# A Mamba scan kernel on eight cores: when a projection and two copies are taken, and an output projection in two halves

**Profile.** How to read it: one execution, slowest core, us unless ns; L and a number is a source line. 1 busy time by engine, 2 the same in 40 slices (tenths; PEclk the granted TensorE clock), 3 DMA queues, 4 the chain that set the end, 5 groups by cost and what they waited for, 6 DMA issues and landing times.

```text
span 1276.3 us, 16564 instructions; the slowest of 8 cores (1267.0 to 1276.3 us)
## 1 busy us (share of the span) xinstructions
PE 1052.0 (82%) x4745; PEld 725.3 (57%) x4745; DVE 1143.2 (90%) x1798; ACT 1019.2 (80%) x2090; POOL 1130.3 (89%) x678
## 2 busy tenths in 40 slices
PE   8987898978888796887978697988889698797566
PEld 6554566555555664655665565656566465555454
DVE  2488998989999899999999999999989999999994
ACT  1578879787986879799898979888887988889672
POOL 0089998989998899999999999999989999999990
PEclk9989888979988799898979999998979999898779
DMA  8361705426080432507052341807044160704103
GB/s 258 127 139 45 182 1 131 121 65 158 16 200 31 105 86 54 137 10 180 1 118 72 81 124 21 188 1 181 23 88 117 40 158 1 184 1 125 59 8 103
DMA packets 73577, 119.31 MB, mean 93 GB/s; under 512 B 6957, under 2 KB 55086, under 8 KB 73230
## 3 DMA queue, kind: packets, MB, share of 16 engines
q1 hardware_dynamic: 71710, 111.46, 35.3%
q10 hardware_dynamic: 1776, 6.79, 1.8%
HBM read 108.32 MB, written 9.90 MB: 93 GB/s over the span
## 4 chain that ended last, share of the span: by engine, by line
DVE 28%; ACT 24%; PE 17%; issue 17%; POOL 11%; DMA 1%; SPq 0%; ACTq 0%; DVEq 0%; POOLq 0%
DVE banks L1203 12%; POOL dbx L1415 9%; ACT banks L940 9%; DVE hs L1203 8%; DVE hc L1214 6%; ACT hc L917 4%; PE banks L589 3%; ACT hc L905 2%; PE banks L764 2%; PE banks L567 2%; POOL hc L1426 2%; PE banks L580 2%; ACT L999 2%; ACT L998 2%; PE banks L754 1%
## 5 line engine op out<-in xcount | busy, mean ns | idle before, releaser
L1415 POOL TENSOR_TENSOR dbx<-dtx,b_all 128x774 f32<-128x774 f32 x512 | 926.5, 1843 | 55.3 <-DVE hs L1203 46.2
L1203 DVE TENSOR_TENSOR_SCAN banks<-banks,dbx 128x387 f32<-128x387 f32 x768 | 690.6, 951 | 12.0 <-ACT banks L940 10.4
L940 ACT ACTIVATE banks<-dt,w 128x387 f32<-128x387 f32 x1024 | 558.1, 583 | 79.4 <-DVE hc L1214 68.0
L764 PE MATMUL banks<-ident,hc 128*128 128x128 f32 x1664 | 257.7, 297 | 77.9 <-DVE ytr L1230 29.8
L764 PEld LDWEIGHTS banks<-ident,hc 128*128 128x128 f32 x1664 | 212.1, 153 | 141.3 <-DVE ytr L1230 36.5
L1203 DVE TENSOR_TENSOR_SCAN hs<-banks,dbx 128x387 f32<-128x387 f32 x256 | 230.1, 945 | 58.5 <-ACT banks L940 58.4
L1214 DVE TENSOR_TENSOR hc<-banks,c_all 128x256 f32<-128x256 f32 x576 | 212.2, 411 | 0.0
L567 PE MATMUL banks<-x,taps 128*128 128x392 f32 x488 | 171.0, 494 | 6.6 <-ACT x L959 5.4
L1426 POOL TENSOR_TENSOR hc<-hs,c_all 128x512 f32<-128x512 f32 x128 | 160.2, 1251 | 0.0
L754 PE MATMUL banks<-hc,ident 128*128 128x256 f32 x384 | 114.3, 432 | 17.5 <-ACT ytr L1052 14.2
L567 PEld LDWEIGHTS banks<-x,taps 128*128 128x128 f32 x488 | 91.4, 196 | 61.6 <-ACT x L959 7.2
(11 more groups left out here) (162 smaller groups left out, 978.7 us busy)
## 6 DMA issues: line engine op xcount, KB each, us to landing
b_all<-bc_scratch SPq DMA_DIRECT2D x126, 392.0 KB, 6.0
c_all<-bc_scratch SPq DMA_DIRECT2D x127, 256.0 KB, 9.7
utok<-u_image SPq DMA_DIRECT2D x16, 392.0 KB
y_scratch<-ytok SPq DMA_DIRECT2D x16, 256.0 KB, 2.2
w<-in_w SPq DMA_DIRECT2D x2, 1932.0 KB, 13.0
late<-in_x ACTq DMA_DIRECT2D x1, 1792.0 KB, 18.9
late<-u_image SPq DMA_DIRECT2D x1, 1792.0 KB, 15.5
late<-in_x ACTq DMA_DIRECT2D x1, 1344.0 KB, 21.4
```

Source lines behind the costliest of these rows:

```text
L764: ins = nc.tensor.matmul(y_ps[:, c * 128:(c + 1) * 128], hc[n % HC_RING][:, e * NEEDED + c * 128:e * NEEDED + (c + 1) * 128], ident[:, :], ...
L940: nc.scalar.activation(ps[:, state(n, e):state(n, e) + LIVE], blk(dt[t % 2], j)[:, 0:LIVE], ACT.Exp, scale=w[scan_of(t)][:, c:c + 1]).then ...
L1203: nc.vector.tensor_tensor_scan(dst, h, dbx[n % BX_RING][:, e * T:e * T + LIVE], 0.0, ALU.mult, ALU.add).then_inc(scan_done, 1)
L1415: nc.gpsimd.tensor_tensor(view(dbx[n % BX_RING], 0, live), view(dtx, j * T, [[0, 2], [1, LIVE]]), view(b_all, 2 * g * T, live), ALU.mult). ...
```

**Old kernel.**

| What | Value |
|---|---|
| Median time (range) | 1283.01 us (1281.42 to 1308.28) |
| Profiled execution | 1278.13 us, span of its slowest core 1276.3 us |
| Span of the 8 cores | 1267.0 to 1276.3 us |
| VectorE busy | 1143.2 us (90%) |
| GpSimd busy | 1130.3 us (89%) |
| TensorE busy | 1052.0 us (82%) |
| ScalarE busy | 1019.2 us (80%) |
| Scans into `hs`, waiting for ScalarE's decays | 58.4 us, 49 times |
| Scans into PSUM, waiting for the same | 10.4 us, 15 times |
| Copies of `y_ps`: VectorE (y0), ScalarE (y1, y2, y3) | x16 of 0.42 us, x48 of 0.36 us |
| One step, 659 to 731 us: VectorE, GpSimd, ScalarE busy | 69.33, 70.51, 61.98 of 72.00 us |

**Reference program.**

```python
def _mamba(u, in_w, conv_w, conv_b, xp_w, dt_w, dt_b, A_log, Dp, out_w):
    xz = u @ in_w.T                                 # 256 -> 2 * 512
    x, z = jnp.split(xz, 2, axis=-1)
    xpad = jnp.pad(x, ((0, 0), (D_CONV - 1, 0), (0, 0)))
    xc = conv_b + sum((xpad[:, k:k + L, :] * conv_w[:, k] for k in range(D_CONV)))
    x = jax.nn.silu(xc)
    xdbl = x @ xp_w.T                               # 512 -> 16 + 16 + 16
    dt = jax.nn.softplus(xdbl[..., :DT_RANK] @ dt_w.T + dt_b)
    Bm = xdbl[..., DT_RANK:DT_RANK + D_STATE]
    Cm = xdbl[..., DT_RANK + D_STATE:]
    A = -jnp.exp(A_log)
    dA = jnp.exp(dt[..., None] * A)
    dBx = (dt * x)[..., None] * Bm[:, :, None, :]
    def step(h, inp):
        a, bx, c = inp
        h = a * h + bx
        return (h, jnp.einsum('bdn,bn->bd', h, c))
    h0 = jnp.zeros((Bb, D_INNER, D_STATE), u.dtype)
    _, ys = jax.lax.scan(step, h0, (dA, dBx, Cm))   # time first
    y = jnp.swapaxes(ys, 0, 1) + x * Dp
    y = y * jax.nn.silu(z)
    return y @ out_w.T

x1 = x.reshape(b * h, w, c)
x2 = x.reshape(b * w, h, c)
y1, y2 = (_mamba(xi, ...).reshape(b, c, h, w) for xi in (x1, x2))
out = jnp.einsum('oc,bchw->bohw', cat_conv_w, jnp.concatenate([y1, y2], axis=1)) + cat_conv_b[None, :, None, None]
return out + x
```

**Modification.**

`dt2` and `dt3` are projected at TensorE's slots 15 and 16 (17 and 17 before) and taken by ScalarE at 17 and 18 (18 and 18 before). `y0` is turned back at slot 17 (13 before) and gated by VectorE behind slot 18 (slot 15 before). The copy of `y_ps` for `y1` goes from ScalarE, slot 20, to VectorE, behind slot 19. The output projection is made in two halves, one ahead of slot 20's sums and one behind them, and ScalarE takes it at slot 22 (21 before). `g3`, which is there in the first step alone, goes from slots 16 and 17 to 11 and 12. No arithmetic is changed.

```diff
--- before.py
+++ after.py
@@ -121,9 +121,9 @@
 
 SCHEDULE = {
     "x0": (0, 1), "x1": (0, 4), "c0": (2, 4), "g0": (3, 5), "h1": (4, 4), "x2": (4, 5), "c1": (5, 7), "g1": (6, 7), "y3": (7, None),
-    "c2": (7, 9), "x3": (8, 9), "z0": (8, 10), "c3": (8, 11), "z1": (8, 12), "g2": (11, 12), "z2": (12, None), "z3": (12, None),
-    "xp": (13, 15), "y0": (13, None), "dt0": (14, 16), "dt1": (14, 16), "g3": (16, 17), "dt2": (17, 18), "dt3": (17, 18),
-    "r0": (20, 20), "g4": (20, 21), "out0": (20, 21), "t0": (21, 22), "t1": (23, 24), "y1": (24, None), "h22": (25, 25),
+    "c2": (7, 9), "x3": (8, 9), "z0": (8, 10), "c3": (8, 11), "z1": (8, 12), "g2": (11, 12), "g3": (11, 12), "z2": (12, None), "z3": (12, None),
+    "xp": (13, 15), "dt0": (14, 16), "dt1": (14, 16), "dt2": (15, 17), "dt3": (16, 18), "y0": (17, None),
+    "r0": (20, 20), "g4": (20, 21), "out0": (20, 22), "t0": (21, 22), "t1": (23, 24), "y1": (24, None), "h22": (25, 25),
     "h23": (25, 26), "h24": (26, 26), "f0": (26, 28), "h26": (28, 29), "f1": (28, 30), "y2": (30, None), "h28": (31, 31),
 }
 FRONT = ("x0", "x1", "c0", "c1", "x2", "x3", "c2", "c3", "xp", "r0", "dt0", "dt1", "dt2", "dt3")
@@ -133,10 +133,12 @@
 SILU_AT = 13
 
 SOFTPLUS_AT = 19
-TAKE_Y_AT = {4: 3, 20: 1, 29: 2}
-
-DVE_COPIES_AT = 12
-GATE_AT = {8: 3, 15: 0, 22: 1, 30: 2}
+TAKE_Y_AT = {4: 3, 29: 2}
+
+DVE_COPIES_AT = {12: ("z2", "z3", "y0"), 19: ("y1",)}
+GATE_AT = {8: 3, 22: 1, 30: 2}
+
+LATE_GATE_AT = {18: 0}
 DTX_AT, LATE_DTX_AT, RESTART_AT = 31, 14, (31, 15)
 
 
@@ -642,13 +644,14 @@
                     else:
                         dt_proj(t, int(name[2]))
 
-                def out_proj(t):
-                    b = take(Item(t, "out0"))
-                    for c in range(HALVES):
-                        for j in range(DB):
-                            ins = nc.tensor.matmul(b[:, c * FEAT:(c + 1) * FEAT], sz[t % 2][:, j * NEEDED + c * 128:j * NEEDED + (c + 1) * 128],
-                                                   w[scan_of(t)][:, W_OUT + j * FEAT:W_OUT + (j + 1) * FEAT], start=(j == 0), stop=(j == DB - 1))
-                    ins.then_inc(work_ready, 1)
+                def out_proj(t, c):
+
+                    b = take(Item(t, "out0")) if c == 0 else work[Item(t, "out0").slot]
+                    for j in range(DB):
+                        ins = nc.tensor.matmul(b[:, c * FEAT:(c + 1) * FEAT], sz[t % 2][:, j * NEEDED + c * 128:j * NEEDED + (c + 1) * 128],
+                                               w[scan_of(t)][:, W_OUT + j * FEAT:W_OUT + (j + 1) * FEAT], start=(j == 0), stop=(j == DB - 1))
+                    if c == HALVES - 1:
+                        ins.then_inc(work_ready, 1)
 
                 def last_out_proj(j):
 
@@ -735,7 +738,7 @@
                     if name == "out0":
                         it = Item(t, "y3")
                         pe.wait_ge(work_free[it.slot], it.freed())
-                        out_proj(t)
+                        out_proj(t, 0)
                     else:
                         turn_back(t, int(name[1]))
 
@@ -868,6 +871,8 @@
                                 turn_back(t, int(name[1]))
                         if n >= SUMS_LAG or not first(t):
                             sums(SLOTS * t + n - SUMS_LAG)
+                        if n == SCHEDULE["out0"][0] and not first(t):
+                            out_proj(t - 1, 1)
                     if last(t):
                         last_out_proj(0)
                         last_out_proj(1)
@@ -1222,12 +1227,12 @@
                     dve.wait_ge(work_ready, it.ready())
                     nc.vector.tensor_copy(nblk(sz[t % 2], j), work[it.slot][:, 0:NEEDED]).then_inc(work_free[it.slot], 1)
 
-                def take_y0(t):
-                    dve.wait_ge(sums_done, SLOTS * t + GP)
-                    if not first(t):
-
-                        dve.wait_ge(work_ready, Item(t - 1, "y2").ready())
-                    nc.vector.tensor_copy(ytr[0][:, :], y_ps[:, 0:NEEDED]).then_inc(ytr_ready, 1)
+                def take_y(t, j):
+                    dve.wait_ge(sums_done, SLOTS * t + GP * (j + 1))
+                    if DB * t + j >= 2:
+
+                        dve.wait_ge(work_ready, Item((DB * t + j - 2) // DB, f"y{(j - 2) % DB}").ready())
+                    nc.vector.tensor_copy(ytr[j % 2][:, :], y_ps[:, 0:NEEDED]).then_inc(ytr_ready, 1)
 
                 def make_taps(j):
                     for k in range(j * DCONV, (j + 1) * DCONV):
@@ -1349,18 +1354,20 @@
                         scan(SLOTS * t + n)
                         if n in GATE_AT:
                             j = GATE_AT[n]
-                            if j == 0:
-                                dve.wait_ge(z_silu, t + 1)
                             if j < DB - 1:
                                 gate(t, j)
                             elif not first(t):
                                 gate(t - 1, j)
                         if weigher(n) == "dve":
                             weigh(SLOTS * t + n)
-                        if n == DVE_COPIES_AT:
-                            take_z(t, 2)
-                            take_z(t, 3)
-                            take_y0(t)
+                        for name in DVE_COPIES_AT.get(n, ()):
+                            if name[0] == "z":
+                                take_z(t, int(name[1]))
+                            else:
+                                take_y(t, int(name[1]))
+                        if n in LATE_GATE_AT:
+                            dve.wait_ge(z_silu, t + 1)
+                            gate(t, LATE_GATE_AT[n])
                         if t == 4 and n == 5:
                             negate_a(1)
                         if t == 4 and n == 5:
```

**After the run.** The edit cost 1.3% of the run time.

The changed kernel took 1299.21 us in the median (1296.19 to 1317.14, 5 runs), beside 1286.51 us of the kernel before on the same chip. The ratio is 1.0127, with a 95% interval of 1.0099 to 1.0154: 1.3% slower. (The ratio leaves out disturbed runs, as the 1317.14 us, and so it is not the quotient of the two medians.)

A forecast was written before the change was run, and what follows sets the result against it. VectorE's scans, held up in places by ScalarE's decays, were taken to bound each step. About 0.5 us saved a step over 15 steps, 7 to 8 us of 1283, gave 1275.5 us, 8 times in 10 between 1263 and 1287.

The forecast's parts named there:

- What bounds the step: Within a step, VectorE's scans set the time, held up in a few places by ScalarE's decays.
- the wait at slot 20: VectorE's 0.89 us wait at slot 20 in the step shown, said to stand behind ScalarE's softplus.
- The softplus about 0.55 us earlier: ScalarE: table load about 0.43 us earlier, slots 16 to 18 also released earlier; slot 20's decays expected about 0.55 us earlier.
- Two gains: One dt copy a slot earlier on ScalarE (0.43 us); VectorE, without slot 15's gate, reaches slots 16 to 18 0.33 us earlier.
- The copy of y1 on VectorE, 0.35 us a step: VectorE copies y1 behind slot 19, about 0.35 us more work, leaving little idle time of the 0.89 us.
- A wait of 0.8 us at the gate of slot 22: TensorE's y1 turn ends some 0.3 us later while VectorE comes 0.5 us earlier: a new wait of about 0.8 us.
- What is gained at slot 20 carries through slot 27: Slot 20 starts about 0.5 us earlier; ScalarE's chain to slot 27 hangs on slot 22's scan, not its gate.
- the 1.23 us wait at slot 27: VectorE's wait at slot 27 in the step shown, expected to absorb the new wait at slot 22's gate.
- The way to a slower kernel: Softplus no earlier and gate's wait not absorbed: 0.35 us and 0.8 us add in 16 steps, about 1301 us; over 2% slower 0.04.

**Why the prediction was wrong.**

**The main cause.** The kernel became 1.27% slower because y0's turn back was moved from TensorE's slot 13 to slot 17. TensorE then had less to do in slots 14 and 15, while ScalarE was copying the rows that the dt projections need (busy share 0.95 and 0.73 before, 0.70 and 0.59 after). Its clock was at the lower level (1.2 GHz) in slot 16 in 93% of the steps (23% before) and in slots 17 and 18 in all of them (23% and 17% before), and dt2 and dt3 were projected in that time: their mean matmul took 801 and 910 ns over 112 steps, against 610 and 550 before. dt3 ended 1.44 us later behind the scan of slot 12 (16.20 against 14.76 us), and the softplus, and with it the decays of slot 20, came 1.16 us later in each step. The kernel before with this move alone took 1292.21 us (ratio 1.0106); with y0 put back, and all the rest of the change kept, 1283.46 us (1.0024); and the changed kernel with three useless matmuls a step added behind x_proj, near where y0's turn had been, 1274.95 us (0.9955). With them the median matmul of the dt projections on the slowest core went back from 792 to 488 ns, what it was before the change; with y0 put back it was 592 ns.

The Trainium skill, "TensorE: Matmul & The Clock Gate", Part 1, names two states of the array's clock, 1.2 GHz when it is idle and 2.4 GHz when it is busy. The two levels are in the trace: a matmul of the dt projections took from 487 to 1017 ns. Here the clock fell although TensorE was not idle throughout, only less busy (0.70 and 0.59), and with the gap filled (1.00 and 0.84 in slots 14 and 15) it still fell in every step, but later.

**What bounds the step: right.** The prediction said that the wait at slot 20 hangs on the softplus. The scan of slot 20 started 4.74 us behind the softplus's table load, in the mean over 112 steps, in the kernel before, in the changed kernel and in all four experiments.

**The softplus about 0.55 us earlier: wrong, and this is the step that failed.** Two gains stood behind it, put at 0.55 us together: 0.43 us, because one of the two copies of dt2 and dt3 moves a slot ahead on ScalarE, and 0.33 us, because VectorE no longer does y0's gate at slot 15. Both were priced from copies and waits of one step of the kernel before, in which TensorE ran at the full clock from slot 14 to slot 18, and TensorE's matmuls were taken as fixed. In the mean the softplus's table load stood 16.57 us behind the scan of slot 12 before and 17.73 us after, 1.16 us later. dt2 and dt3 did move ahead, but ScalarE then waited for the dt projections: 36.8 us in all on the slowest core, up from 15.8 us. In each of the 112 steps after the change the load came less than 1.6 us behind the end of dt3 on TensorE: it hung on TensorE's matmuls, not on ScalarE's copies.

The two gains fared differently at the full clock. The gate's is there: with y0's turn and gate moved and nothing else, the steps without low clock took 20.35 us from slot 12 to slot 20, against 20.77 us of such steps before, 0.4 us less. The copy's is not: with y0 put back, where dt2 and dt3 keep their new slots, the load came 15.93 us behind the scan of slot 12 in the 40 steps whose clock fell early and was back for all dt projections, and 16.02 us in the 34 such steps before, 0.09 us and not 0.43 us earlier.

**The copy of y1 on VectorE, 0.35 us a step: about right in size, and it did not decide.** The copy took 0.41 us in the mean, and VectorE was busy 8.0 us more over 16 steps. The kernel with y0 put back keeps the copy, and the split projection, at a ratio of 1.0024.

**A wait of 0.8 us at the gate of slot 22: wrong.** It was expected from the half of the output projection behind slot 20's sums. VectorE never stood idle for more than 0.22 us before that gate in the 112 steps, and not at all in the step shown. The new wait stood at the other gate, y0's behind slot 18 (1.57 us in that step, 1.06 us in the mean), and cost nothing by itself: with that gate behind slot 20 it vanished, and the kernel took 1305.88 us, no less than the changed one.

**What is gained at slot 20 carries through slot 27: right as to the chain, but a loss was carried.** From slot 20 to slot 27 a step took 14.97 us before and 14.98 us after. The chain there kept its length, so the delay at slot 20 went whole into the step. Whether the 1.23 us wait at slot 27 would have taken up a wait at the gate of slot 22 is not shown, as there was none.

**The way to a slower kernel.** The time named for it, 1301 us, is near the measured one by chance. Its condition, that the softplus starts no earlier, came true, but two other things were to add up, the copy of y1 and 0.8 us of waiting at the gate of slot 22. The copy is in the kernel with y0 put back, which is 0.2% slower than the kernel before, and the wait did not come. A softplus that starts later was not in the sum at all.

**What to carry to other kernels.**

When an item is moved on TensorE, look also at the place it leaves: if the engine waits there, the item may be what holds the clock, and the price is paid by whatever comes next. Price a chain that runs through TensorE at both levels of the clock, with the level that the rows of those very slots show, and over many steps: one step at full clock hid the loss here. If a needed item has to leave such a gap, filler work can be worth its time; the three matmuls of 1.46 us a step (697.38 to 698.84 us) turned 1.3% slower into 0.5% faster.

**What the runs showed of the hardware that was not expected.**

A fall of the clock costs by where it lands. In the kernel before, 34 of 112 steps had a fall that began within 8.5 us of slot 12's scan, with 3.4 us at the lower level up to slot 20, and they took 20.76 us to slot 20, as the steps without one did (20.77); the 26 with a fall that began 8.5 to 12 us behind it took 23.11 us. In the changed kernel the steps of the first kind had 12.2 us at the lower level and took 22.53 us. What decides whether a step with little to do for TensorE falls early or late was not tried; with y0's move alone the clock did not fall at all in that stretch in 34 steps of 112. With y0 put back or the gap filled it fell in every step, as in the changed kernel, but the first of these kernels lost only 0.2% and the second gained 0.5%: the first fall of a step began 8.5 to 12 us behind slot 12's scan in 48 steps of the changed kernel, in 30 with y0 put back and in 7 with the gap filled.
